# Attention in passes of 256 query columns, the key rows' halves summed in two PSUM banks, and two row blocks left for the end

**Trace summary.** How to read it: one execution, slowest core, us unless ns; L and a number is a source line. 1 busy time by engine, 2 the same in 40 slices (tenths; PEclk the granted TensorE clock), 3 DMA queues, 4 the chain that set the end, 5 groups by cost and what they waited for, 6 DMA issues and landing times.

```text
span 706.9 us, 25202 instructions; the slowest of 8 cores (695.8 to 706.9 us)
## 1 busy us (share of the span) xinstructions
PE 635.8 (90%) x9568; PEld 366.6 (52%) x9568; DVE 402.4 (57%) x775; ACT 518.4 (73%) x602; POOL 198.0 (28%) x373
## 2 busy tenths in 40 slices
PE   1595898999999999999999999998999998999984
PEld 1352345555465555465556656545555655665442
DVE  4465658887755735543221342363777667677593
ACT  2322048633597878889999999999699989997266
POOL 1112027722033322211222211343442331333114
PEclk9999897999999999999999999999999999999998
DMA  8999415322221300000221110254030320140303
GB/s 191 159 208 177 89 33 175 103 80 91 61 61 34 121 2 32 2 3 3 32 32 22 29 18 32 61 115 98 3 121 25 100 93 22 44 152 32 120 30 119
DMA packets 22434, 51.70 MB, mean 73 GB/s; under 512 B 3504, under 2 KB 9904, under 8 KB 22320
## 3 DMA queue, kind: packets, MB, share of 16 engines
q1 hardware_dynamic: 13392, 38.93, 17.5%
q0 software_dynamic: 8928, 11.18, 11.1%
HBM read 52.34 MB, written 8.39 MB: 86 GB/s over the span
## 4 chain that ended last, share of the span: by engine, by line
PE 65%; DMA 9%; DVE 8%; ACT 7%; issue 7%; POOL 2%; DVEq 0%; ACTq 0%; POOLq 0%; SPq 0%
PE pj L817 16%; PE pj L863 16%; PE yab L1003 14%; PE sps L948 10%; ACT Pr L1514 5%; DMA wkb<-wk 3%; DMA wvb<-wv 3%; DMA wqb<-wq 2%; PE pj L882 2%; PE pj L1066 2%; PE sps L918 1%; PE sps L950 1%; DMA xin<-xq 1%; PE pj L918 1%; PE yab L882 1%
## 5 line engine op out<-in xcount | busy, mean ns | idle before, releaser
L1514 ACT ACTIVATE Pr<-sps,negc 128x1024 bf16<-128x1024 f32 (+2 forms) x416 | 425.9, 1088 | 45.8 <-PE sps L950 38.5
L1003 PEld LDWEIGHTS yab<-Vsb,Pr 64*128 64x128 bf16 (+2 forms) x5160 | 163.7, 97 | 98.9 <-issue 65.4
L1003 PE MATMUL yab<-Vsb,Pr 64*128 64x65 bf16 (+2 forms) x5160 | 195.0, 193 | 13.2 <-ACT Pr L1514 3.1
L948 PE MATMUL sps<-QY,Ksb 64*128 64x512 bf16 (+2 forms) x480 | 151.2, 346 | 4.8 <-ACT Pr L1514 3.4
L950 PE MATMUL sps<-QY,Ksb 64*128 64x512 bf16 (+2 forms) x480 | 152.7, 349 | 0.0
L1653 POOL TENSOR_TENSOR Pr<-Pr,mk_sb 128x172 bf16<-128x172 bf16 x192 | 98.2, 530 | 170.7 <-ACT Pr L1514 154.4
L948 PEld LDWEIGHTS sps<-QY,Ksb 64*128 64x128 bf16 x480 | 40.5, 94 | 40.4 <-issue 28.3
L1137 DVE TENSOR_TENSOR Vsb<-pj,bvb 128x512 bf16<-128x512 f32 x44 | 29.7, 688 | 55.6 <-PE pj L817 29.8
L1142 DVE TENSOR_SCALAR Ksb<-pj,bkc 128x384 bf16<-128x384 f32 x32 | 19.3, 615 | 47.3 <-PE pj L817 31.0
L817 PE MATMUL pj<-wpb,QY 64*128 64x512 bf16 x288 | 40.6, 376 | 0.7 <-issue 0.2
L950 PEld LDWEIGHTS sps<-QY,Ksb 64*128 64x128 bf16 x480 | 40.3, 94 | 0.5
(11 more groups left out here) (257 smaller groups left out, 952.7 us busy)
## 6 DMA issues: line engine op xcount, KB each, us to landing
xin<-xkv SPq DMA_DIRECT2D x21, 512.0 KB, 3.6
xr<-xq SPq DMA_DIRECT2D x16, 512.0 KB, 4.4
xin<-xq SPq DMA_DIRECT2D x12, 512.0 KB, 4.3
out<-xr SPq DMA_DIRECT2D x10, 512.0 KB, 2.7
out<-xr SPq DMA_DIRECT2D x12, 256.0 KB, 2.0
wkb<-wk POOLq DMA_DIRECT2D x4, 512.0 KB, 13.6
wvb<-wv POOLq DMA_DIRECT2D x4, 512.0 KB, 8.7
wqb<-wq POOLq DMA_DIRECT2D x4, 512.0 KB, 11.5
```

Source lines behind the costliest of these rows:

```text
L948: PE.matmul(ps[:, 0, off:off + w], Ksb[0:64, g, hp, kc:kc + 128], QY[0:64, t, hp, 0:w], start=True, stop=True, tile_position=(0, 0))
L1003: mm = PE.matmul(yab[0:m, at:at + 65], Pr[low:low + high, s % 4, hd, off + b:off + b + m], Vsb[low:low + high, c, 65 * h:65 * h + 65], sta ...
L1514: A.activation(out=Pr[:, s % 4, :, 0:wide], in_=score_place(("qk", s))[:, :, 0:wide], func=AF.Exp, bias=negc[:, k:k + 1], scale=0.125).the ...
```

**Timings so far.**

| what | value |
|---|---|
| median of 3 runs | 707.19 us (706.36 to 707.21) |
| the profiled execution's own time | 708.15 us |
| its span (slowest core; all cores 695.8 to 706.9) | 706.9 us |
| PE / PEld busy | 635.8 us (90%) / 366.6 us (52%) |
| ACT busy | 518.4 us (73%) |
| DVE busy | 402.4 us (57%) |
| POOL busy | 198.0 us (28%) |
| exponentials (ACT) | 416, 425.9 us |
| products with values (PE) | 5160 matmuls, 195.0 us |
| chain of waits | PE 65%, DMA 9%, DVE 8%, ACT 7%, issue 7% |

**Task.**

```python
q = heads(ln(x) @ Wq + bq); k = heads(ln(x) @ Wk + bk); v = heads(ln(x) @ Wv + bv)   # 16 heads of 64
att = jnp.einsum('bhtd,bhsd->bhts', q, k) * (1.0 / math.sqrt(D))
att = softmax(where(tril and cols % 4 != 3, att, -inf))
y = einsum('bhts,bhsd->bhtd', att, v)
x = x + _layernorm(y @ Wp + bp)                      # "O" units below
x = x + _layernorm(_layernorm(x) @ W[idx] + b[idx])  # "F" units below; idx from a Gumbel argmax
```

**Patch.**

- A pass is a tile, a pair of heads and 256 query columns (two chunks to a step in tiles 0 to 2); in tile 3 the upper 256 columns are two passes of 128 (four chunks to a step). 72 passes and 448 steps, before 32 and 416.
- Every product with the values is split over the two 64-row halves. Each half sums into its own bank (both heads in it), and a new VectorE operation, `ysum`, adds the two banks into SBUF; the reciprocal and the scaling read from there, and the next pass waits for `ysum` only. The form with 128 rows and the half steps are gone.
- `Pr` has six buffers in place of four.
- O of blocks 12 to 14 and F of 10 to 13 become fill in tile three; the tail is F of 14 and O and F of 15. `finish` moves from VectorE to GpSimd, the loads of Wp, W and the residual rows start at other steps, and all orders, and who evicts what, are new. Of the fill pairs more are in the 64-row form.

```diff
+NPR = 6
...
-DIAG = [[0], [1], [2, 5], [3, 4]]
+DIAG = [[[0, 1], [2, 3], [4, 5]], [[0, 1], [2]]]
...
-def steps_of(t):
-    full = [[(c, 512, 0)] for c in range(6 * t)]
-    diag = []
-    for js in DIAG:
+def step_groups(t, lo):
+    old = list(range(6 * t))
+    diag = [[6 * t + j for j in js] for js in DIAG[lo > 0]]
+    if t < 3 or lo == 0:
+        return [old[i:i + 2] for i in range(0, 6 * t, 2)] + diag
+    if lo == 256:
+        return [old[i:i + 4] for i in range(0, 16, 4)] + [[16, 17, 18, 19], [20]]
+    return [old[i:i + 4] for i in range(0, 16, 4)] + [[16, 17, 18, 19]]
+def steps_of(t, lo, hi):
+    out = []
+    for chunks in step_groups(t, lo):
         off, parts = 0, []
-        for j in js:
-            parts.append((6 * t + j, 512 - N0[j], off))
-            off += 512 - N0[j]
-        diag.append(parts)
-    return full + diag
+        for c in chunks:
+            j = c - 6 * t
+            end = 512 - N0[j] if j >= 0 else 512
+            w = min(hi, end) - lo
+            m0, m1 = max(lo, end - band_of(j)), min(hi, end)
+            band = (m0 - end + BAND, m1 - end + BAND, m0 - lo) if j >= 0 and m1 > m0 else None
+            parts.append((c, lo, w, off, band))
+            off += w
+        assert off <= 512
+        out.append(parts)
+    return out
+PASSES = [(t, hp, lo, lo + 256) for t in range(3) for hp in range(8) for lo in (0, 256)]
+PASSES += [(3, hp, lo, hi) for lo, hi in ((0, 256), (256, 384), (384, 512)) for hp in range(8)]
...
-TAIL = [10, 11, 12, 13, 14, 15]
+for _k, _pass in enumerate(PASSES):
+    FIRST.append(len(STEPS))
+    STEPS += [(_k, parts) for parts in steps_of(_pass[0], *_pass[2:])]
+    LAST.append(len(STEPS) - 1)
+NS, NK = len(STEPS), len(PASSES)
+BASE = [FIRST[16 * t] for t in range(NT)]
+TAIL = [14, 15]
...
-    return mid
+    return mid + f[10] + f[11] + o[12] + o[13] + f[12] + f[13] + o[14]
...
-    out = [("tailf", 10), ("ylast", 0), ("tailb", 12), ("tailf", 11), ("taile", 12)]
-    for s in TAIL[3:]:
-        out += [("tailb", s), ("taile", s)]
-    for s in TAIL[2:]:
-        out += [("tailt", s), ("tailf", s)]
-    return out
+    return [("tailb", 15), ("ylast", 0), ("taile", 15), ("tailf", 14), ("tailt", 15), ("tailf", 15)]
...
-TWO_BY = ("pps15ppsspps8psssp5sspsp8spps5p16")
-assert sum(c == "P" for c in token_order(ORDER["pe"])) * 2 + sum(c == "p" for c in token_order(ORDER["pe"])) == 4 * NP
+TAKEN_BY = ("ad7adddaadadda6d11aaad7aadaaadaada4dadddad4aadaadadadaadaad5aad5aaddaadaaad20a5dddaddadddaaadaaaddda"
+            "d8adaddda4da4dadada5dada7daddadad10")
+TWO_BY = ("s21psspsppsps4psspsppsspsspsspspspsp4sspspsp8ssp8")
...
         def qk(s):
             k, parts = STEPS[s]
-            t, hp = k // 8, k % 8
-            if s == 2 * FIRST[k] and hp % 4 == 0:
+            t, hp, lo, _ = PASSES[k]
+            if s == FIRST[k] and hp % 4 == 0 and lo == 0:
                 qk_ready(t, hp)
             place_free(("qk", s))
             ps = score_place(("qk", s))
-            for c, w, off in parts:
+            for c, q0, w, off, _ in parts:
                 g, kc = c // 3, 128 * (c % 3)
                 PE.matmul(ps[:, 0, off:off + w], Ksb[0:64, g, hp, kc:kc + 128],
-                          QY[0:64, t, hp, 0:w], start=True, stop=True, tile_position=(0, 0))
+                          QY[0:64, t, hp, q0:q0 + w], start=True, stop=True, tile_position=(0, 0))
                 mm = PE.matmul(ps[:, 1, off:off + w], Ksb[64:128, g, hp, kc:kc + 128],
-                               QY[64:128, t, hp, 0:w], start=True, stop=True, tile_position=(64, 0))
+                               QY[64:128, t, hp, q0:q0 + w], start=True, stop=True, tile_position=(64, 0))
             mm.then_inc(s_qk, 1)
...
-                    PE.wait_ge(s_ynorm, k)
+                    PE.wait_ge(s_ysum, k)
...
-        def pv(s, part):
+        def pv(s):
             k, parts = STEPS[s]
-            hp = k % 8
-            begins, ends = s == 2 * FIRST[k], s == 2 * LAST[k] + 1
-            if part == 1:
-                PE.wait_ge(s_pvhalf, HALF_N[s])
-            else:
-                pv_ready(s)
-                if not begins and (part == 2) != (s - 1 not in HALF_N):
-                    PE.wait_ge(s_pv, s)
-            rows = [(0, 128, hd) for hd in range(2)] if part == 2 else [
-                (64 * row, 64, row ^ part ^ (s % 2)) for row in range(2)]
-            for i, (c, w, off) in enumerate(parts):
+            _, hp, lo, _ = PASSES[k]
+            pv_ready(s)
+            n = blocks_of(k)
+            first = s == FIRST[k]
+            for c, q0, w, off, _ in parts:
                 for b in range(0, w, 128):
                     m = min(128, w - b)
-                    first = begins and part != 1 and i == 0 and b == 0
-                    for low, high, hd in rows:
-                        h, at = 2 * hp + hd, 512 * hd + 65 * (b // 128)
-                        mm = PE.matmul(yab[0:m, at:at + 65],
-                                       Pr[low:low + high, s % 4, hd, off + b:off + b + m],
-                                       Vsb[low:low + high, c, 65 * h:65 * h + 65],
-                                       start=first, stop=(ends and part != 0), skip_group_check=True,
-                                       tile_position=(low, 0))
-            mm.then_inc(s_pv if part > 0 else s_pvhalf, 1)
+                    for hd in range(2):
+                        h, at = 2 * hp + hd, 65 * (n * hd + (q0 + b - lo) // 128)
+                        for row in range(2):
+                            low = 64 * row
+                            mm = PE.matmul(yab[0:m, 512 * row + at:512 * row + at + 65],
+                                           Pr[low:low + 64, s % NPR, hd, off + b:off + b + m],
+                                           Vsb[low:low + 64, c, 65 * h:65 * h + 65],
+                                           start=first, stop=s == LAST[k], skip_group_check=True,
+                                           tile_position=(low, 0))
+                        first = False
+            mm.then_inc(s_pv, 1)
...
+        def ysum(k):
+            n = 130 * blocks_of(k)
+            if k >= 3:
+                V.wait_ge(s_ynorm, k - 2)
+            V.wait_ge(s_pv, LAST[k] + 1)
+            V.reduce_sum(out=ys[:, k % 3, 0:n], in_=yab[:].rearrange("p (r f) -> p f r", r=2)[:, 0:n, :],
+                         axis=AX.X).then_inc(s_ysum, 1)
...
         def zinv(k):
-            V.wait_ge(s_pv, 2 * LAST[k] + 2)
-            V.reciprocal(out=zi[:, k % 2, :].rearrange("p (h b) -> p h b", h=2),
+            V.wait_ge(s_ysum, k + 1)
+            V.reciprocal(out=zi[:, k % 3, 0:2 * blocks_of(k)].rearrange("p (h b) -> p h b", h=2),
                          in_=sums(k)[:, :, :, 64]).then_inc(s_zinv, 1)
         def ynorm(k):
+            n = blocks_of(k)
             V.wait_ge(s_zinv, k + 1)
             if k >= 4:
                 V.wait_ge(*turn_done(("Y", k - 4)))
             for hd in range(2):
-                op = V.tensor_tensor(out=Yp[:, k % 4, :].rearrange("p (b h d) -> p h b d", h=2, d=64)[:, hd],
+                op = V.tensor_tensor(out=Yp[:, k % 4, 0:128 * n].rearrange("p (b h d) -> p h b d", h=2, d=64)[:, hd],
                                      in0=sums(k)[:, hd, :, 0:64],
-                                     in1=zi[:, k % 2, 4 * hd:4 * hd + 4].unsqueeze(2).broadcast_to([128, 4, 64]),
+                                     in1=zi[:, k % 3, n * hd:n * hd + n].unsqueeze(2).broadcast_to([128, n, 64]),
                                      op=ALU.mult)
             op.then_inc(s_ynorm, 1)
...
         def exp(s):
             k, parts = STEPS[s]
-            wide = sum(w for _, w, _ in parts)
-            if s == 2 * FIRST[k] and k % 4 == 0:
-                A.wait_ge(s_negc, NEGC_N[k // 8, k % 8 // 4])
+            t, hp, lo, _ = PASSES[k]
+            wide = sum(part[2] for part in parts)
+            if s == FIRST[k] and hp % 4 == 0 and lo == 0:
+                A.wait_ge(s_negc, NEGC_N[t, hp // 4])
             A.wait_ge(s_qk, s + 1)
-            if s >= 4:
-                A.wait_ge(s_pv, s - 3)
-            A.activation(out=Pr[:, s % 4, :, 0:wide], in_=score_place(("qk", s))[:, :, 0:wide], func=AF.Exp,
-                         bias=negc[:, k:k + 1], scale=0.125).then_inc(s_exp, 1)
+            if s >= NPR:
+                A.wait_ge(s_pv, s - NPR + 1)
+            A.activation(out=Pr[:, s % NPR, :, 0:wide], in_=score_place(("qk", s))[:, :, 0:wide], func=AF.Exp,
+                         bias=negc[:, 8 * t + hp:8 * t + hp + 1], scale=0.125).then_inc(s_exp, 1)
...
+        def finish(s):
+            x = xr[s % 4]
+            G.wait_ge(s_fin, 2 * s + 2)
+            G.tensor_scalar(out=x[:], in0=x[:], scalar1=sml[:, s % 4, 1:2], scalar2=None,
+                            op0=ALU.subtract).then_inc(s_done, 1)
...
```

More of the change, by code:

```diff
@@ L70, with y_passes @@
-TAIL = [10, 11, 12, 13, 14, 15]
+for _k, _pass in enumerate(PASSES):
[5 more added lines that the diff above has]
+TAIL = [14, 15]
```

(100 more changed lines are left out.)

266 lines of the change are left out of this document (114 added, 152 removed), and 6 rows, old and new, of the table NAMES.

**Forecast.** TensorE and ScalarE together were taken to bound the kernel where the change acts. Sum: 707 - 27 (tail) + 24 (moved fill) + 5 (ScalarE) - 10 (stretch from 100 to 650 us), about 699 us, range 686 to 711.

**Effect.** Run time went up by 4.5%.

The changed kernel takes 740.5 us (738.5 to 742.7), the kernel before 707.2 us in the same runs: ratio 1.0454, 95% interval 1.043 to 1.0478, that is 32 us slower. One line on the change above is wrong: counted from the orders in the two kernels, 36 of 83 fill pairs are in the 64-row form, before 39 of 76, so not more of them.

A forecast was written before the change was run, and what follows sets the result against it.

The forecast's parts named there:

- The tail: Behind the last product with values: removing seven units of 3.8 us each shortens the 55 us stretch by about 27 us.
- The moved work: Units taken from the end become fill before the last pass ends: 7 x 3.4, about 24 us more for PE.
- ScalarE: In the attention: 32 more exponentials add 8 us where ACT is nearly full, plus some copies; 5 us counted.
- I estimate 10 us of the stretch from 100 to 650 us back: Attention: fewer form changes, no half-step or scaling waits, and six buffers letting PE and ACT drift return 10 us.
- strongest way to the other side: Attention: ScalarE limits, moved 24 us find no gaps, 72 pass ends cost waits: about 714 us; slower given 0.26.
- VectorE's bank sums: On VectorE: the sums add some tens of us of load, which it has spare.

**Why the prediction was wrong.**

Predicted were 699 us, range 686 to 711; measured were 740.5. The attention, the four tiles of queries that come between the first projections and the tail, became longer by more than the tail became shorter.

**The tail: right.** Seven of its units were to leave and take 27 us with them. The stretch behind the last product with values fell from 55.2 to 29.5 us, 25.7 less. The stretch ahead of the attention fell by 7.3 us as well, which the prediction did not have.

**The moved work: right in size, wrong as a plain sum.** It was priced at 24 us of TensorE's stream; the columns of the attention rose from 453.6 to 477.9 us. With three quarters of that work left out of the last tile, tile three, the kernel kept its time (ratio 1.0465 to before, against 1.0454 for the changed kernel). With nearly as much left out in tile two it lost 4.7 us.

**ScalarE: near in size, not the limit of the whole attention.** The prediction had 8 us more of exponentials and counted 5; 10 came (425.9 to 436.4). But ScalarE idles 152 us in the four tiles, before 95; it waits for scores. In tile three, where it is 88% busy, it does hold TensorE up: with the moved work thinned there, TensorE's idle time behind ScalarE rose from 13.9 to 23.5 us on the mean core.

**The step that failed: "I estimate 10 us of the stretch from 100 to 650 us back".** It was taken from the changes between the 128-row and the 64-row form of TensorE's matmuls, the waits between the half steps, the wait for the scaling and more buffers. The changes of form did give back 10.6 us (291 of them cost 35.9, 215 now 25.3), and smaller items some 6. The rest of the stretch went the other way. The attention grew by 67.5 us, of which 24.3 are the moved columns, and those the shorter tail pays back. The slowdown is the other 43 us: time in which TensorE stands, or streams at 1.2 GHz. Gaps of over 0.3 us between its matmuls took 42.5 us more (15.9 to 58.4), and columns at the lower clock 17.7 more (3.8 to 21.5); the changes of form and smaller items give back 17. This is the main cause of the measured outcome. What the estimate named did come back, 17 us of it; the prediction had no term for TensorE standing more than before. Its strongest way to the other side, 714 us, had ScalarE as the limit and a wait at each of 72 ends of passes; it fell short by 26 us, and the waits for the new bank sums at those ends are only 1.8 us.

By tile, what is beyond the columns grew by about 9 us in tile zero, 14 in tile one, 12 in tile two and 8 in tile three. On the mean of the eight cores the attention grew by 61.5 us: 24.0 of columns, 23.8 of gaps behind waits for other engines, 15.3 of gaps with no wait, 14.7 of columns at the lower clock, less 16.4 for changes of form and smaller items.

What makes TensorE stand was found in parts, none of which covers it alone:

- **It waits for the other engines.** This is the largest part of the account. On the mean core TensorE's idle time behind such waits went from 10.6 to 29.2 us, most of it behind ScalarE (6.7 to 13.9) and VectorE (3.1 to 12.9). Two runs show that these waits, and not TensorE's work, set much of the length: 18.0 us of columns left out of tile three brought 14.3 us more in gaps behind them and no gain in time, and 15.4 us left out of tile two brought 8.3 us more and a gain of 4.7. Which of the new orders makes them was not isolated.
- **It runs out of instructions.** The passes of 256 columns and the products in 64-row halves make 12117 matmuls of 9568. On the mean core TensorE stands 13.1 us (10 to 17) in the middle of work with no wait, before 0.3, and the stops end 2.4 us (median; 80% of them 2.2 to 2.8) after a 16 KB instruction packet has started. In the kernel before, splitting the matmuls of the scores into 256 columns and nothing else brought 6.7 us of such stops and cost 10 us (715.1 us; ratio 1.0145, interval 1.0104 to 1.0186). In the changed kernel, leaving out one of each two concurrent products of values took the stops down to 1.3 us and gained 4.2 us (733.5 us), while the clock fell and hid part of it. This is the one part with a run behind it that leaves no work out.
- **`finish` on GpSimd.** The last subtraction of each row block moved from VectorE to GpSimd, and the prediction passed this over. The instruction takes 2.86 us there, 0.74 on VectorE. VectorE's scaled addition of two SBUF operands went from 1305 to 1600 ns on the mean: 1911 ns where it overlaps with that instruction, 1333 where it doesn't. Cut to 8 columns, it gave 5.1 us back (733.7 us). The Trainium skill (SBUF — State Buffer, Who interferes with whom) says that a VectorE instruction with two SBUF inputs contends with a GpSimd instruction that reads SBUF; the means here agree with it.
- **Where the new order puts the fill.** Tile two has 31.8 us more columns (118.4 to 150.2): 13.9 of projections that tile one did before, and 16.4 of output products that tile three did. Yet tile one did not get shorter (119.0 to 120.3 us). Leaving out three quarters of six output units in tile two gave 4.7 us back (733.9 us).
- **VectorE's bank sums.** The prediction said that VectorE has the time for them to spare. Cutting them short gave 736.0 us, no difference that can be told (ratio 1.0436, interval 1.0376 to 1.0496), so that holds.

The lower clock goes with the idle time. In tile zero of the changed kernel 27.3 us ran at 1.2 GHz in one stretch from 101.1 us, after waits of 1.0 and 0.4 us for ScalarE. Of the next five drops two follow stops without a wait, as at 244.4, behind 1.84 us, and three follow waits for VectorE of 0.8 to 2.6 us. Over the eight cores there are 50 drops in the attention, 13 before, and just ahead of 11 of the 50 the longest idle stretch was a stop without a wait. So most of the lower clock goes with the waits for other engines. How much of the 17.7 us each of the two kinds causes was not measured.

**What stays open.** The three gains above (4.2, 5.1 and 4.7 us) are 14 of 32 us if they add, and that they add isn't shown: fill in tile two, half of the products and the bank sums left out together gave 731.7 us, 6.5 us less than the changed kernel, with the clock down to 0.91. The remainder, some 18 us, was not isolated. That TensorE waits more for the other engines is measured; that the new orders, which are all changed at once, are the reason is argued and not shown, as undoing them under the new passes was not tried.

**What to carry to other kernels.**

Count instructions of TensorE, not only columns: where a run of small matmuls uses up a 16 KB block (here about 240 instructions) in less time than the 2.4 us from the start of a packet to the end of a stop here, it stops, and no wait in the profile names it; look for "issue" in the middle of a unit. Work moved from a tail into a stretch where TensorE is 96% busy is neither free nor priced by its length: ask at each point of the order which engine waits. Leaving the moved work out shows it: where TensorE's columns go and its waits for another engine grow by nearly as much, that other engine sets the pace there. And a run that leaves matmuls out can lower TensorE's clock, as half of the products did here (0.96 to 0.93), so read the granted clock beside its time.

**What the runs showed of the hardware that was not expected.**

- Two concurrent 64-row products of 65 columns take 2 x 15.7 ns at the full clock, one 128-row product 32.3: nearly equal. A change of form between neighbours costs about 0.12 us each time (with all products in the 128-row form 86 us over 718 changes, in the changed kernel 25 over 215).
- A second half step that waits for the first to leave the array starts 0.45 us after it, for 0.13 us of work; with half steps throughout, the kernel before took 769.4 us.
- Leaving out one of each two concurrent products, which leaves the time they take in the stream the same (31.4 ns for a pair, 31.3 for a single one), lowered the mean granted clock from 0.955 to 0.970 down to 0.926 to 0.942. The Trainium skill (TensorE: Matmul & The Clock Gate, What's actually happening) says that the clock follows how busy the array has been; the direction agrees.
